# GpSimd splits x ahead of P's work, Q/K and V change banks from row to row, and VectorE takes the scores' maximum before V's low halves

## The edit

It has four parts. GpSimd's split of row r + 2 moves from behind to in front of its work on P of row r. ScalarE normalises both halves of row r + 2 in one place, in front of P's high half, where before the second half came at the end of the row. The two pairs of PSUM banks for Q/K and V change places from row to row: the first two groups of a row now go where the last two groups of the row before were, and the last two go where V was; the waits follow. VectorE takes the scores' maximum and subtracts it in front of V's low halves.

```diff
+        def qk_bank(r, g):
+            return ((QKB, QKB + 1, VB, VB + 1), (VB, VB + 1, QKB, QKB + 1))[r % 2][g]
+        def v_bank(r, b):
+            return VB + b if r == N1 else qk_bank(r, b)
...
-            src = ps[:, (QKB, QKB + 1, VB, VB + 1)[g], 0:ROW]
+            src = ps[:, qk_bank(r, g), 0:ROW]
...
-            bank = (VB if r == N1 else QKB) + b
+            bank = v_bank(r, b)
...
             split_xn(0, 1)
-            normalise_p(0, 0)
-            p_low(0, 0)
-            split_xn(0, 2)
             for i in range(B):
                 ahead = i + 1 < B
-                for r in range(1, N1):
+                for r in range(1 if i else 0, N1):
+                    if ahead or r + 2 < N1:
+                        split_xn(i, r + 2)
                     normalise_p(i, r)
                     p_low(i, r)
-                    if ahead or r + 2 < N1:
-                        split_xn(i, r + 2)
...
             def project_qk(i, r, groups):
                 pe.wait_ge(xn_lo, i * R1 + r + 1)
                 for g in groups:
-                    if r and g < 2:
-
-                        pe.wait_ge(v_lo, i * R2 + 2 * (r - 1) + g + 1)
-                    elif r == 1:
+                    if r and g < KC:
+
+                        pe.wait_ge(qk_lo, i * R4 + 4 * (r - 1) + KC + g + 1)
+                    if r and g >= KC:
+
+                        pe.wait_ge(v_lo, i * R2 + 2 * (r - 1) + g - KC + 1)
+                    if r == 1 and g < KC:
 
                         pe.wait_ge(res_done, (i + 1) * R2)
-                    if r and g >= 2:
-
-                        pe.wait_ge(qk_lo, i * R4 + 4 * (r - 1) + g + 1)
...
                     if r < N1 and (ahead or r + 2 < N1):
-                        normalise(i, r + 2, (0,))
+                        normalise(i, r + 2)
                     if i == 0 or r > 1:
                         p_high(i, r - 1)
...
                         v_high(i, r, (1,))
                         if r >= 2 and late_o:
                             read_o(i, r - 2)
-                        if ahead or r + 2 < N1:
-                            normalise(i, r + 2, (1,))
...
                     if r < N1:
+                        softmax_shift(i, r)
                         v_low(i, r)
-                        softmax_shift(i, r)
```

More of the change, by code:

```diff
@@ L247, in window_attention_block, with qk_parts @@
         CLEAR = TAP_WORDS // 16
-        def qk_parts(u, g):
-            src = ps[:, (QKB, QKB + 1, VB, VB + 1)[g], 0:ROW]
+        def qk_bank(r, g):
+            return ((QKB, QKB + 1, VB, VB + 1), (VB, VB + 1, QKB, QKB + 1))[r % 2][g]
+        def v_bank(r, b):
+            return VB + b if r == N1 else qk_bank(r, b)
+        def qk_parts(u, r, g):
+            src = ps[:, qk_bank(r, g), 0:ROW]
             h = QK_ORDER[g]
@@ L530, in project_qk @@
                         for kc in range(KC):
-                            m = nc.tensor.matmul(tokens(qk_parts(0, g)[1]), wqk[:, u, kc, h * P:(h + 1) * P],
+                            m = nc.tensor.matmul(tokens(qk_parts(0, r, g)[1]), wqk[:, u, kc, h * P:(h + 1) * P],
                                                  xn[:, v, r % 2, kc, :, 0:T], start=(n == 0 and kc == 0),
@@ L759, in qk_high @@
                     act.wait_ge(qk_done, i * R4 + 4 * r + g + 1)
-                    nc.scalar.mul(*qk_parts(0, g), 1.0 / UP).then_inc(qk_hi, 1)
+                    nc.scalar.mul(*qk_parts(0, r, g), 1.0 / UP).then_inc(qk_hi, 1)
             def v_high(i, r, banks=range(2)):
@@ L943, in qk_low @@
                     dve.wait_ge(qk_hi, i * R4 + 4 * r + g + 1)
-                    low(*qk_parts(1, g), 1.0 / UP, qk_parts(0, g)[0]).then_inc(qk_lo, 1)
+                    low(*qk_parts(1, r, g), 1.0 / UP, qk_parts(0, r, g)[0]).then_inc(qk_lo, 1)
             def v_low(i, r, banks=range(2)):
```

## What the kernel has to compute

```python
x = (x - bn_mean) * g + bn_beta                      # per channel
qk = einsum('oc,bchw->bohw', w_qk, xw)               # xw: x cut into windows
v = einsum('oc,bchw->bohw', w_v, xw)
attn = softmax(einsum('bnqd,bnkd->bnqk', q, k) * scale, axis=-1)
x_spa = einsum('bnqk,bnkd->bnqd', attn, vh)
c3, c5, c7 = (depthwise(v, w) for w in (w_conv3, w_conv5, w_conv7))   # inside each window
xc = x_spa * attn_w + c3 * c3_w + c5 * c5_w + c7 * c7_w + v
out = shortcut + einsum('oc,bchw->bohw', w_proj, xc)
```

## Baseline

| | us |
|---|---|
| median of 3 runs | 536.09 (534.98 to 550.73) |
| the profiled execution, its own time | 533.52 |
| its span on the slowest core | 531.7 |
| TensorE (PE) busy | 474.7 (89%) |
| VectorE (DVE) busy | 340.3 (64%) |
| ScalarE (ACT) busy | 315.1 (59%) |
| GpSimd (POOL) busy | 264.5 (50%) |
| longest chain, share of PE | 67% |
| longest chain, share of POOL / DVE / ACT / DMA | 7% / 7% / 5% / 4% |

### Its profile

How to read it: one execution, slowest core, us unless ns; L and a number is a source line. 1 busy time by engine, 2 the same in 40 slices (tenths; PEclk the granted TensorE clock), 3 DMA queues, 4 the chain that set the end, 5 groups by cost and what they waited for, 6 DMA issues and landing times.

```text
span 531.7 us, 26992 instructions; the slowest of 8 cores (520.8 to 531.7 us)
## 1 busy us (share of the span) xinstructions
PE 474.7 (89%) x12386; PEld 367.0 (69%) x12386; DVE 340.3 (64%) x673; ACT 315.1 (59%) x582; POOL 264.5 (50%) x275
## 2 busy tenths in 40 slices
PE   4788998989899899998899899987999989997994
PEld 4555766768767676777776677666966766777872
DVE  5577777743796667662686666762488667663693
ACT  7677888753535777762444687763353767752430
POOL 7545565550454675671345467554065465742130
PEclk9899999998999999998999999999899999997998
DMA  6534443433034466545024535547004353483007
GB/s 184 145 70 78 69 80 58 55 56 123 2 121 68 78 99 115 139 61 147 2 96 67 82 93 97 148 79 164 2 3 132 47 70 43 107 140 44 2 15 229
DMA packets 99522, 45.36 MB, mean 85 GB/s; under 512 B 70224, under 2 KB 99024, under 8 KB 99408
## 3 DMA queue, kind: packets, MB, share of 16 engines
q1 hardware_dynamic: 99408, 43.62, 40.2%
HBM read 13.99 MB, written 12.85 MB: 50 GB/s over the span
## 4 chain that ended last, share of the span: by engine, by line
PE 67%; issue 8%; POOL 7%; DVE 7%; ACT 5%; DMA 4%; SPq 1%; ACTq 0%; DVEq 0%
PE ps L531 18%; PE ps L544 13%; PE ps L660 11%; PE ps L619 8%; PE ps L592 7%; PE ps L638 4%; PE ps L569 3%; DMA pt<-ph 3%; DVE mx L957 2%; POOL xn L447 2%; POOL xn L443 2%; POOL ph L458 2%; PE ps L511 1%; DMA xb<-in_x 1%; ACT ph L783 1%
## 5 line engine op out<-in xcount | busy, mean ns | idle before, releaser
L531 PE MATMUL ps<-xn,wqk 128*128 128x392 f16 x768 | 142.9, 335 | 7.2 <-POOL xn L447 5.1
L452 POOL TENSOR_TENSOR Pn<-Pn,rs 128x392 f32<-128x392 f32 x64 | 54.1, 865 | 128.7 <-DVE rs L971 128.7
L531 PEld LDWEIGHTS ps<-xn,wqk 128*128 128x128 f16 x768 | 69.4, 96 | 60.4 <-POOL xn L447 6.1
L465 POOL TENSOR_TENSOR xc<-O,xc 128x392 f16<-128x392 f32 x47 | 43.1, 932 | 115.5 <-ACT xc L804 115.5
L544 PE MATMUL ps<-wv,xn 128*64 128x128 f16 x3072 | 95.6, 223 | 1.9 <-issue 1.9
L544 PEld LDWEIGHTS ps<-wv,xn 128*64 128x64 f16 x3072 | 89.4, 112 | 10.6 <-issue 9.7
L660 PE MATMUL ps<-xc,wp 128*128 128x392 f16 x384 | 68.3, 329 | 4.6 <-DVE xb L1004 2.5
L914 DVE SCALAR_TENSOR_TENSOR vc<-ps,vc 128x512 f16<-128x512 f32 x64 | 44.1, 690 | 41.7 <-ACT vc L769 41.2
L775 ACT ACTIVATE Pn<-Pn 128x392 f32<-128x392 f32 x64 | 34.4, 537 | 59.3 <-DVE Pn L962 59.3
L749 ACT ACTIVATE xf<-xb,bna 128x392 f32<-128x392 f32 x64 | 66.6, 1059 | 0.4 <-DMA xb<-in_x 0.4
L592 PEld LDWEIGHTS ps<-pt,vc 64*64 64x64 f16 x3072 | 49.5, 152 | 19.6 <-issue 14.4
(11 more groups left out here) (72 smaller groups left out, 611.0 us busy)
## 6 DMA issues: line engine op xcount, KB each, us to landing
out_x<-xb SPq DMA_DIRECT2D x12, 784.0 KB, 4.8
xb<-in_x SPq DMA_DIRECT2D x8, 784.0 KB, 7.3
xb<-in_x SPq DMA_DIRECT2D x6, 448.0 KB, 3.6
xb<-in_x SPq DMA_DIRECT2D x6, 336.0 KB, 3.4
out_x<-xb SPq DMA_DIRECT2D x2, 980.0 KB, 5.5
xb<-in_x SPq DMA_DIRECT2D x2, 588.0 KB, 8.7
out_x<-xb SPq DMA_DIRECT2D x2, 588.0 KB, 5.6
pt<-ph SPq DMA_TRANSPOSE x64, 4.2
```

The lines of the kernel that those rows point to most:

```text
L452: nc.gpsimd.tensor_tensor(Pw[:, b], Pw[:, b], rs[:, b].unsqueeze(2).broadcast_to([P, N2, T]), ALU.mult).then_inc(p_ready, 1)
L465: nc.gpsimd.tensor_tensor(xc[:, 1, r % 2, :, t], O[:, :, r, t], xc[:, 0, r % 2, :, t], ALU.subtract).then_inc(xc_lo, 1)
L531: m = nc.tensor.matmul(tokens(qk_parts(0, g)[1]), wqk[:, u, kc, h * P:(h + 1) * P], xn[:, v, r % 2, kc, :, 0:T], start=(n == 0 and kc == 0 ...
```

## Measured

The edit cost 3.6% of the run time.

The changed kernel takes 555.5 us (median; 553.58 to 557.02) against 536.57 us for the kernel before, 1.0361 times as long, with an interval of 1.0311 to 1.0412. It is slower by about 19 us. Times of kernels are medians of all their executions, while ratios and intervals use only executions in which neither die was slowed by a lower clock, so a ratio can differ a little from the quotient of two medians. In the profiled execution the slowest core's span is 552.0 us against 531.7 us, and its own time is 554.73 us.

A forecast was written before the change was run, and what follows sets the result against it. TensorE was taken to bound the kernel, busy 474.7 us of the 531.7 us span. Split of x -6, turned P in rows +3 and image ends +4 gave +1 us: 536.5 us predicted, range 529 to 543 us.

The forecast's parts named there:

- The wait for the split of x goes away: TensorE's wait between rows for GpSimd's split of x should go: some 24 rows at 0.2 to 0.3 us, 5 to 7 us gained.
- P's low half comes about 1.1 us later: On P's path, V's low halves on VectorE and x's second half on ScalarE make P's low half about 1.1 us later.
- Half of the rows wait 0.2 to 0.3 us for the turned P: At the attention product, about half of the rows wait some 0.2 to 0.3 us for the turned P: 3 us lost.
- The ends of images cost 1.4 us each: At image ends, V's two low halves add 1.4 us to the wait for turned P, in about three places: 4 us lost.
- The other banks were counted as help only: At the start of the next Q/K, the other banks take V's low halves off; no separate size was given.
- The rival that was named: No slack for turning P: every row waits about 0.9 us, not 0.3 for x; about 549 us; slower by over 2%: 0.06.

## Looking back

### Why the prediction was wrong

The main cause of the slower kernel is VectorE's new order: two low halves of V (1.28 us together) between the scores' maximum and the softmax's sum put every step of P later. With V's low halves alone put back in front of the maximum, the changed kernel took 546.35 us in place of 555.5 us, or 7.8 instead of 18.9 us above the kernel before of the same series. Added alone to a kernel that has only the new banks, the order takes 540.83 us up to 553.65 us. And with ScalarE's second half of x placed behind P's high half, the kernel takes 543.22 us with the old order and 557.35 us with the new one. That is 9 to 14 us out of 19.

The forecast was 536.5 us, a range of 529 to 543 us and 0.89 for a time within 2%. TensorE's time was split into phases, each from its first matmul to the first of the next, with the wait at its end; means of 8 cores in one execution of each kernel. Point by point:

- *The wait for the split of x goes away, 5 to 7 us gained.* Right in kind and nearly in size: the wait, 5.1 us before, is gone, and the scores' phases with it fell from 46.2 to 42.0 us, 4.2 us gained. But most of the gain was not kept, because in a shorter row TensorE comes to the attention product sooner and waits there. A kernel with the new banks and the same late P, but the split and x in their old places, spent 49.7 us on the scores and 44.5 us on the Q/K groups up to the attention product; the changed kernel spent 42.0 and 50.4 us. Before, the two were 46.2 and 43.9 us.
- *P's low half comes about 1.1 us later.* About right: it ends 7.62 us behind the maximum's start instead of 6.73 us, 0.89 us later, and the high half 1.15 us later. The maximum itself starts 0.32 us earlier after the first score matmul, so from there the low half is 0.59 us later and the issue of the second transpose 1.04 us. The delay was thought to come from VectorE and ScalarE alike. In a row the two run side by side: with V's low halves back in front, the low half still ended at 7.55 us, and with x's second half moved behind P's high half, at 7.62 us. Only both edits gave 6.73 us.
- *Half of the rows wait 0.2 to 0.3 us for the turned P, 3 us lost.* This step was mis-sized. The first Q/K groups of images 2 to 4, with the wait that ends them, went from 43.9 to 50.4 us, 6.5 us lost. The slack of the turned P, the time between its arrival and TensorE's need of it, was taken from one row. It isn't the same in all rows: the attention product waited 0.35 us in one and up to 3.2 us at the last image's end.
- *The ends of images cost 1.4 us each, 4 us in all.* The delay there was 1.19 us (7.62 against 6.43 us), and three ends cost 3.4 us. The last image was left out, and its end was the dearest: 3.8 us. On the mean of 8 cores TensorE idled 2.42 us ahead of the last attention product instead of 0.68 us, and the 240 convolution matmuls behind it took 9.16 us instead of 7.26 us. On the slowest core they took 9.49 us at a granted clock of 0.73, before 7.25 us at 1.00. With V's low halves in front again this phase took 15.1 us, against 14.9 in the kernel before and 18.7 in the changed one.
- *Nothing was said of the first image.* Here lies the largest term that was missed. ScalarE reads the taps behind P's high half. These reads began 1.15 us later behind the maximum (6.34 against 5.19 us), and TensorE's tap products waited 7.4 us for them (0.8 us before) on the slowest core. The second Q/K groups of that image, with this wait, and its V went from 44.3 to 51.7 us, 7.4 us lost. This is not the order on VectorE alone: with that taken back they still took 50.8 us, and with x's half moved as well 49.1 us. Added to the new banks alone, the order took them from 44.4 to 49.4 us.
- *The other banks were counted as help only.* They put row 1's first Q/K groups where the last residual of the image before is still being read, 0.75 us at each of three image ends. The phase lost 2.8 us, and the banks alone made the kernel 2.3 us slower (1.0051 times, 1.0006 to 1.0097).

The sum was -6 + 3 + 4 = +1 us. Measured by the same phases it is -4.2 + 6.5 + 3.4 + 3.8 + 7.4 + 2.8, with 1.0 us elsewhere, +20.7 us. The step that failed is that the delay of P, whose size was about right, was priced only at the attention product of a typical row and at three image ends. It also holds what stands behind P in ScalarE's program, and the last image. The rival that was named, no slack left for turning P in any row, had 549 us. Its own terms give more: 24 rows at 0.6 us are 14.4 us, and with the 4 us of the image ends that is about 554.5 us. That this lies near the measured time is luck: a wait of 0.9 us in every row did not come (nine waits, 14.3 us), and the first image and the banks are not in it. Its direction was right.

What stays open: with both P's path as before and the new places of the split and of x, the kernel took 543.22 us, 2.4 us above the banks alone, with overlapping intervals. Whether those places gain or lose by themselves was not settled; one execution of each shows the scores' phases 5.5 us shorter (42.7 against 48.2 us) and the first image's second Q/K groups and V 4.7 us longer (49.1 against 44.4 us). Nor is it shown why V's low halves back in front of the maximum gave back 3.3 us at the turned P of the rows. P's low half ended only 0.07 us earlier behind the maximum, and counted from the row's first score matmul the first transpose was issued at 7.53 us, as in the changed kernel (7.56 us); the second was issued 0.22 us earlier (8.93 against 9.15 us).

### What to carry to other kernels

Before an operation is moved on an engine, follow what stands behind it on every other engine up to where the bound engine waits: here 1.28 us between a maximum and a sum went through ScalarE, GpSimd and a DMA transpose, and held unrelated reads that came behind P in program order. A wait that is taken away is a gain only if the next operand is ready in time too: here 4.2 us gained at the split of x stood against 6.5 us lost at the turned P, the next thing that TensorE waited for. Price such a delay separately in the first item, in the steady rows, at each boundary and in the last item; the steady row was the cheapest of them. When buffers change places by parity, check at each boundary of the outer loop who used that buffer last.

### What was not expected of the hardware

One wait of TensorE may have cost more than its own length. After 3.20 us of idling ahead of the last attention product, the same 240 convolution matmuls took 2.24 us longer (9.49 against 7.25 us) at a granted clock of 0.73, a stretch partly at 1.2 and partly at 2.4 GHz. The clock had also been low in the kernel before, 0.75 in the 13.6 us ahead of these matmuls, but had come back to 1.00 by their start. The cores bear the link out, though no run changed this wait alone: in the changed kernel the seven cores that idled 2.08 to 3.20 us took 8.78 to 9.95 us for these matmuls, and the one that idled 0.60 us took 7.25 us. It is not the length of this one idle alone: with V's low halves back in front of the maximum one core idled 1.07 us and took 8.78 us, while in the kernel before one idled 1.32 us and took 7.26 us. The Trainium skill, TensorE: Matmul & The Clock Gate, section "What's actually happening", describes a gate with these two levels that follows how busy the engine has been; the trace agrees with the 0.73 and 1.00.
